# Attention transposes shifted scores, and the exponential moves to the way out of PSUM

## The diff under test

GpSimd subtracts each row's minimum from the score tile, in place, in SBUF. TensorE transposes these shifted scores, and ScalarE takes the exponential of both halves as it moves them out of PSUM. The tiles `probs` are gone, and so are ScalarE's pass over the tile in SBUF and VectorE's copy of a half. TensorE now waits for `scores_ready` ahead of every score tile and for `shifted` ahead of every transpose; GpSimd spreads v between its subtractions and loads the v of the next sequence ahead.

```diff
--- before.py
+++ after.py
@@ -550,7 +550,6 @@
         far_ends = sb("far_ends", [ROWS, 2], BF16)
         scores = [sb(f"scores{i}", [P, S]) for i in range(GT)]
         minus_max = sb("minus_max", [P, GT])
-        probs = [sb(f"probs{i}", [P, S]) for i in range(2)]
         probs_t = [sb(f"probs_t{i}", [P, KT, GT * P]) for i in range(2)]
         v_batch = sb("v_batch", [P, 2, KT, H, DH])
         v_head = [sb(f"v_head{i}", [P, KT, VW]) for i in range(2)]
@@ -567,7 +566,7 @@
         z_in = [sem(f"z_in{t}") for t in range(KT)]
         far_in, far_set, near_set = sem("far_in"), sem("far_set"), sem("near_set")
         dve_passed, pool_passed = sem("a_dve_passed"), sem("a_pool_passed")
-        qk_done, scores_ready, exp_done = sem("qk_done"), sem("scores_ready"), sem("exp_done")
+        qk_done, scores_ready, shifted = sem("qk_done"), sem("scores_ready"), sem("shifted")
         transposed = [sem(f"transposed{i}") for i in range(2)]
         copied = [sem(f"copied{i}") for i in range(2)]
         pv_done, pv_copied, back_done, inv_ready, ctx_written = (
@@ -623,14 +622,19 @@
                     pool.dma_start(v_batch[:, bass.ds(b % 2, 1)].rearrange("p o t h d -> p (o t) (h d)"),
                                    scratch["v"][bass.ds(b % B, 1)].rearrange("o p t n -> (o p) t n")).then_inc(v_in, 16)
 
-                def head_v(b, h):
-                    for slot in range(2):
-                        n = b * H + h
-
-                        wait_apart(pool, pv_done, n * 2 - 1 + slot, pool_passed)
-                        nc.gpsimd.tensor_copy(v_head[slot][:, :, 0:DH],
-                                              v_batch[:, bass.ds(b % 2, 1), :, bass.ds(h, 1), :].rearrange("p o t i d -> p (o t i) d")
-                                              ).then_inc(v_head_ready, 1)
+                def spread_v(b, h, slot):
+                    wait_apart(pool, pv_done, (b * H + h) * 2 - 1 + slot, pool_passed)
+                    nc.gpsimd.tensor_copy(v_head[slot][:, :, 0:DH],
+                                          v_batch[:, bass.ds(b % 2, 1), :, bass.ds(h, 1), :].rearrange("p o t i d -> p (o t i) d")
+                                          ).then_inc(v_head_ready, 1)
+
+                def head_of(b, h):
+                    for t in range(KT):
+                        wait_apart(pool, scores_ready, (b * H + h) * KT + t + 1, pool_passed)
+                        nc.gpsimd.tensor_scalar(scores[t % GT][:, :], scores[t % GT][:, :], minus_max[:, t % GT:t % GT + 1], None,
+                                                ALU.subtract).then_inc(shifted, 1)
+                        if t % GT == 1:
+                            spread_v(b, h, t // GT)
 
                 for slot in range(2):
                     nc.gpsimd.memset(v_head[slot][:, :, :], 0.0).then_inc(v_head_set, 1)
@@ -640,15 +644,18 @@
                 pool.wait_ge(v_head_set, 4)
                 load_v(0)
                 pool.wait_ge(v_in, 16)
-                head_v(0, 0)
+                load_v(1)
+                head_of(0, 0)
                 with pool.Fori(1, H) as h:
-                    head_v(0, h)
+                    head_of(0, h)
                 with pool.Fori(1, B) as b:
 
-                    load_v(b)
                     wait_apart(pool, v_in, b * 16 + 16, pool_passed)
+                    wait_apart(pool, v_head_ready, b * H * 2, pool_passed)
+                    load_v(b + 1)
                     with pool.Fori(0, H) as h:
-                        head_v(b, h)
+                        head_of(b, h)
+                pool.wait_ge(v_in, (B + 1) * 16)
 
             @block.tensor
             def _(pe):
@@ -658,8 +665,7 @@
                         pe.wait_ge(rows_in[slot], (h // 2 + 1) * ROW_DMAS * 16)
 
 
-                    if isinstance(n, int) and n in (2, 3):
-                        pe.wait_ge(scores_ready, n - 1)
+                    wait_count(pe, scores_ready, n - 1)
                     for c in range(S // 512):
                         far = FAR[t] if c == 0 else 0
                         ins = nc.tensor.matmul(qk_ps[t % 2][:, c, :], q_rows[slot][:, t * P:(t + 1) * P],
@@ -676,8 +682,7 @@
                 def transpose_probs(h, t, back=None):
 
                     n = h * KT + t
-                    if isinstance(n, int) and n == 0:
-                        pe.wait_ge(exp_done, 1)
+                    pe.wait_ge(shifted, n + 1)
 
 
 
@@ -688,7 +693,7 @@
                     for half in range(2):
                         for k in range(HALF):
                             kt = half * HALF + k
-                            ins = nc.tensor.transpose(pt_ps[half][:, k, :], probs[t % 2][:, kt * P:(kt + 1) * P], ident[:, :])
+                            ins = nc.tensor.transpose(pt_ps[half][:, k, :], scores[t % GT][:, kt * P:(kt + 1) * P], ident[:, :])
                         ins.then_inc(transposed[half], 1)
 
                 def products(g, slot, part):
@@ -746,17 +751,11 @@
             def _(act):
                 def exponentials(h, t):
                     n = h * KT + t
-                    act.wait_ge(scores_ready, n + 1)
-
-                    nc.scalar.activation(probs[t % 2][:, :], scores[t % GT][:, :], ACT.Exp, scale=-1.0,
-                                         bias=minus_max[:, t % GT:t % GT + 1]).then_inc(exp_done, 1)
-
-                def copy_half(h, t):
-                    n, g = h * KT + t, h * 2 + t // GT
-                    act.wait_ge(transposed[1], n + 1)
-
-                    nc.scalar.activation(probs_t[t // GT][:, HALF:KT, (t % GT) * P:(t % GT + 1) * P], pt_ps[1][:, :, :],
-                                         ACT.Copy).then_inc(copied[1], 1)
+                    for half in range(2):
+                        act.wait_ge(transposed[half], n + 1)
+
+                        nc.scalar.activation(probs_t[t // GT][:, half * HALF:(half + 1) * HALF, (t % GT) * P:(t % GT + 1) * P],
+                                             pt_ps[half][:, :, :], ACT.Exp, scale=-1.0).then_inc(copied[half], 1)
 
                 def copy_products(g):
                     act.wait_ge(pv_done, g + 1)
@@ -764,13 +763,9 @@
 
                 def head(h, first=False):
                     for t in range(KT):
-                        exponentials(h, t)
-                        if t > 0:
-                            copy_half(h, t - 1)
-                        elif not first:
-                            copy_half(h - 1, KT - 1)
                         if t % GT == 0 and not first:
                             copy_products(h * 2 + t // GT - 2)
+                        exponentials(h, t)
 
                 head(0, first=True)
                 with act.Fori(0, BH // 2 - 1) as i:
@@ -778,7 +773,6 @@
                     head(i * 2 + 2)
                 head(BH - 1)
                 groups = BH * 2
-                copy_half(BH - 1, KT - 1)
                 copy_products(groups - 2)
                 copy_products(groups - 1)
 
@@ -787,18 +781,13 @@
                 def add_positions(h, t):
                     n = h * KT + t
                     dve.wait_ge(z_in[t], (h + 1) * 16)
+                    wait_count(dve, transposed[1], n + 1 - GT)
                     wait_apart(dve, qk_done, n + 1, dve_passed)
 
                     nc.vector.tensor_tensor_reduce(
                         out=scores[t % GT][:, :], in0=qk_ps[t % 2][:, :, :].rearrange("p a k -> p (a k)"), in1=z[t][:, :],
                         scale=1.0, scalar=3.0e38, op0=ALU.add, op1=ALU.min,
                         accum_out=minus_max[:, t % GT:t % GT + 1]).then_inc(scores_ready, 1)
-
-                def copy_half(h, t):
-                    n, g = h * KT + t, h * 2 + t // GT
-                    dve.wait_ge(transposed[0], n + 1)
-                    nc.vector.tensor_copy(probs_t[t // GT][:, 0:HALF, (t % GT) * P:(t % GT + 1) * P], pt_ps[0][:, :, :]
-                                          ).then_inc(copied[0], 1)
 
                 back = back_ps[:, 0:P].rearrange("q (j v) -> q j v", v=VW)
 
```

## The program it belongs to

```
scores = q k^T / sqrt(16) + q . pos_emb + k . pos_emb      # 128 (batch, head) pairs, 1024 x 1024 each
probs  = softmax(scores, axis=-1)
ctx    = probs @ v
```

## Where the time went without the edit

| | before |
|---|---|
| median of three runs | 5099.27 us |
| the profiled execution | 5096.41 us, span 5094.7 us |
| TensorE busy | 4549.3 us (89%) |
| VectorE busy | 3591.6 us (70%) |
| ScalarE busy | 3042.2 us (60%) |
| GpSimd busy | 565.0 us (11%) |

### One profiled run, no edit

The page is one execution under the profiler, slowest core; times in us unless marked ns, Lnnn a source line. Parts: engine busy times, 40 slices in busy tenths (PEclk is TensorE's granted clock), DMA queues, the critical chain, the costliest instruction groups (busy, mean ns, idle before and its releaser), DMA issues. The chain is left out here.

```text
span 5094.7 us, 125969 instructions
## 1 busy us (share of the span) xinstructions
PE 4549.3 (89%) x46208; PEld 3564.2 (70%) x46208; DVE 3591.6 (70%) x6044; ACT 3042.2 (60%) x3872; POOL 565.0 (11%) x983
## 2 busy tenths in 40 slices
PE   7759998998999997999999999999999986888774
PEld 4449998998998985666666666666666654555553
DVE  4427776776776776888888888888888853345443
ACT  3336665665666655777777777777777741222221
POOL 0011011111101000000000000000000001132343
PEclk8867887887887788999999999999999988999987
DMA  8999999999999998999999999999999984244455
GB/s 197 224 237 388 392 382 382 387 382 376 384 384 382 379 389 244 247 253 244 256 242 254 243 254 246 244 256 242 254 243 255 244 246 159 91 151 135 149 166 174
DMA packets 1533032, 1369.70 MB, mean 269 GB/s; under 512 B 287232, under 2 KB 1365632, under 8 KB 1525056
## 3 DMA queue, kind: packets, MB, share of 16 engines
q1 hardware_dynamic: 1505920, 1214.45, 77.4%
q0 software_dynamic: 26880, 152.09, 9.3%
HBM read 736.03 MB, written 629.93 MB: 268 GB/s over the span
## 5 line engine op out<-in xcount | busy, mean ns | idle before, releaser
L519 DVE TENSOR_TENSOR z<-q_ps,units 128x1024 f32<-128x1024 f32 x928 | 1127.8, 1224 | 483.6 <-PE q_ps L448 176.7
L792 DVE CUSTOM_DVE_ANT_0 scores<-qk_ps,a_z 128x1024 f32<-128x1024 f32 x1024 | 1253.6, 1224 | 263.8 <-PE qk_ps L665 248.5
L480 ACT ACTIVATE units<-k_ps 128x1024 f32<-128x1024 f32 x928 | 975.9, 1059 | 617.9 <-PE k_ps L462 428.0
L751 ACT ACTIVATE probs<-scores,minus_max 128x1024 f32<-128x1024 f32 x1024 | 1172.4, 1145 | 51.9 <-DVE minus_max L792 51.9
L691 PE MATMUL pt_ps<-a_ident,probs 128*128 128x128 f32 x8192 | 1102.2, 278 | 1.2 <-DVE probs_t L800 0.5
L691 PEld LDWEIGHTS pt_ps<-a_ident,probs 128*128 128x128 f32 x8192 | 891.7, 141 | 158.7 <-issue 154.2
L448 PE MATMUL q_ps<-falling,queries 96*128 96x128 bf16 x7424 | 872.7, 275 | 119.3 <-DVE z L519 118.8
L462 PE MATMUL k_ps<-rising,keys 96*128 96x128 bf16 x7424 | 862.8, 273 | 45.1 <-DMA keys<-k_tiles_all 40.9
L448 PEld LDWEIGHTS q_ps<-falling,queries 96*128 96x128 bf16 x7424 | 783.7, 193 | 141.2 <-DVE z L519 132.9
L462 PEld LDWEIGHTS k_ps<-rising,keys 96*128 96x128 bf16 x7424 | 786.8, 192 | 48.4 <-issue 45.0
L758 ACT ACTIVATE probs_t<-pt_ps 128x512 f32<-128x512 f32 x1024 | 608.7, 594 | 336.1 <-PE pt_ps L691 336.1
(11 more groups left out here) (117 smaller groups left out, 3134.6 us busy)
## 6 DMA issues: line engine op xcount, KB each, us to landing
z_all<-z SPq DMA_DIRECT2D x928, 512.0 KB, 9.5
a_z<-z_all SPq DMA_DIRECT2D x640, 512.0 KB, 4.4
keys<-k_tiles_all POOLq DMA_DIRECT2D x324, 256.0 KB, 7.4
a_z<-z_all SPq DMA_DIRECT2D x128, 448.0 KB, 6.4
a_z<-z_all SPq DMA_DIRECT2D x128, 384.0 KB, 5.5
a_z<-z_all SPq DMA_DIRECT2D x128, 320.0 KB, 4.3
queries<-q_tiles_all POOLq DMA_DIRECT2D x96, 256.0 KB, 8.6
q_rows<-q_rows_all SPq DMA_DIRECT2D x768, 32.0 KB, 2.8
```

Of the source, the lines that this page charges most:

```text
L480: nc.scalar.activation(to, k_ps[step % 2].rearrange("p a c -> p (a c)").rearrange("p (k r q) -> p r q k", q=QS, r=STEPS), ACT.Copy).then_i ...
L519: nc.vector.tensor_tensor(z[step % SLOTS].rearrange("p q (c k) -> p q c k", k=QS), q_ps[step % 2].rearrange("p a (q c k) -> p (a q) c k", ...
L751: nc.scalar.activation(probs[t % 2][:, :], scores[t % GT][:, :], ACT.Exp, scale=-1.0, bias=minus_max[:, t % GT:t % GT + 1]).then_inc(exp_d ...
L792: nc.vector.tensor_tensor_reduce(out=scores[t % GT][:, :], in0=qk_ps[t % 2][:, :, :].rearrange("p a k -> p (a k)"), in1=z[t][:, :], scale= ...
```

## A guess before measuring

The prediction took TensorE to bound attention at 2.14 us a tile, so savings elsewhere counted nothing; 5099 us plus about 5 us gave 5104 us, range 5085 to 5175 us.

## Timing with the edit

New time over old: 1.1488, so slower.

The changed kernel took 5860.27 us (median of four runs, 5856.93 to 5862.87) against 5100.77 us before (that kernel had a fourth run by then): a ratio of 1.1488, 95% interval 1.1473 to 1.1502. I had forecast 5104 us, with 5175 us as the upper end.

What follows compares the result with a forecast made beforehand.

Steps and rivals of the forecast that it cites:

- TensorE bounds attention before the change: Attention stage: TensorE is busy 400.00 of 400.00 us and sets the tile time of 2.14 us.
- The savings on VectorE and ScalarE are worth nothing: Attention tile: 0.68 us of copying off VectorE and ScalarE's shorter passes don't reach the end, as neither engine sets the tile time.
- The exponential out of PSUM costs what the copy did: ScalarE, per attention tile: two passes over 512 elements out of PSUM, about 2 x 0.594 = 1.19 us.
- GpSimd's subtraction takes 0.93 to 1.66 us and so fits: GpSimd, per attention tile: four subtractions and one copy of v make at most 6.94 us against four tiles of 8.56 us.
- The latency of the added step is covered: Attention: GpSimd's step adds no latency, since TensorE makes a tile's scores two tiles ahead of its transposes.
- Two added waits on TensorE cost 0 to 40 us: TensorE, per attention tile: two more waits, conditions long met, 0 to 20 ns each, over 1024 tiles.
- the sum: Whole kernel: 5099 us plus about 5 us, giving the predicted 5104 us.
- The strongest case against: Attention: a subtraction of about 2.3 us makes GpSimd set the tile at 2.375 us, kernel about 5340 us.
- the break-even near 2.07 us: GpSimd in attention: the length of one subtraction up to which its work still fits TensorE's tile time.
- a slower form: GpSimd in attention: one of two causes named for a subtraction of about 2.3 us, a slower form of the instruction.
- VectorE in the way: GpSimd in attention: the other cause named for a subtraction of about 2.3 us, VectorE's add getting in its way.

## Review

### Why the prediction was wrong

The main cause of the slowdown is the length of GpSimd's subtraction, 2.833 us for a tile of 128 x 1024. With the copies of v, GpSimd was busy without pause and a tile took 2.880 us, against the 2.141 us before, when TensorE was the one without pause; over 1024 tiles, 1024 x 0.739 = 757 us of the measured 760 us. With the same subtraction written in GpSimd's two-tensor form, 1.893 us each, the kernel took 5103.8 us against 5100.07 us before, a ratio of 1.0006 (0.9996 to 1.0015).

- **TensorE bounds attention before the change.** Right. It was busy for 400.00 us of 400, and each of the three variants in which GpSimd stayed under 2.14 us a tile (no subtraction, half of its elements, the two-tensor form) came back to the time of before.
- **The savings on VectorE and ScalarE are worth nothing.** Right. With the subtraction left out, VectorE was busy for 245.57 us of 400 in place of 351.57, ScalarE for 215.78 in place of 312.95, and the kernel took 5098.18 us against 5096.72 us.
- **The exponential out of PSUM costs what the copy did, two passes of about 0.594 us.** Right: 595 ns a pass.
- **GpSimd's subtraction takes 0.93 to 1.66 us and so fits.** Wrong, and this is the step that failed: 2.833 us. I took the slope of GpSimd's other operations, a copy of 128 elements and memsets, and gave it to an operation that had no row in the trace. Measured alone, the copy of 1024 elements took 1.033 us, the memset 0.951 us and the subtraction of a scalar 2.850 us. The upper end, 1.53 ns an element, was no rate of the copy either: it came from a copy of 128 elements and a memset of 8, and the copy's own slope between two sizes is (1033 - 612)/512 = 0.82 ns an element.
- **The latency of the added step is covered, since TensorE makes scores two tiles ahead.** Right. With only 512 of the 1024 elements shifted (1.567 us) the step is still there, and the kernel took 5098.28 us, a ratio of 1.0003 (0.9994 to 1.0013).
- **Two added waits on TensorE cost 0 to 40 us.** The lower end holds. The kernel without the subtraction has both and lies within 8 us of the time of before; the 5 us that the sum gave them can't be told from nothing.
- **The strongest case against: a subtraction of 2.3 us would bring 5340 us.** The mechanism was the right one, and so was the break-even near 2.07 us: 1.893 us (the two-tensor form) cost nothing, 2.194 us (768 of the 1024 elements, one run) cost 103 us, 2.833 us cost 760 us. The size was too small by 0.53 us an instruction, and it was told as the exception. Of the two causes named for it, a slower form is borne out: alone, the scalar form took 2.850 us and the two-tensor form 1.893 us. VectorE in the way is none: those 2.850 us were measured while VectorE was idle for 24 us.

With the upper bound of 1.66 us only 20% under the break-even, and a rate borrowed from other operations, the range should have reached far beyond 5340 us.

The GPSIMD Engine Reference of the Trainium skill, section "Elementwise — side-by-side cycle accounting", puts the shortest loop bodies (its k ≤ 2) at 1.03 cycles an element, at 1.2 GHz thus about 0.86 ns, and the add of two tensors at about 2.6 cycles. By the first figure a tile would take about 0.9 us, by the second about 2.2 us, both estimates from that page of the Trainium skill. The copy's 0.82 ns an element agrees with the first; the subtraction of a scalar, at 2.51 ns, doesn't, and the measurement decides. The two-tensor form, with a column spread over the row as its second input, took 1.893 us and so less than the second. Section "Engine selection" of the same page of the Trainium skill calls operations with one input roughly line-rate on GpSimd; here that holds for the copy and not for the subtraction of a scalar.

### What to carry to other kernels

Work that moves to an engine with idle time is free only up to the pace of the bound engine, so the duration of the new instruction is the first question, and here it was the whole one. If no row shows that operation at that size, a copy's or a memset's rate on the same engine doesn't stand in for it: measure the instruction alone first, or give the forecast a tail as wide as the doubt. And look at the columns of the engines in a stretch of the stage: the one that is full sets the time, and as long as it stays full, relief for any other is worth nothing: here 106 us of 400 taken off VectorE bought nothing.

### What the runs showed of the hardware

GpSimd's subtraction of a scalar of each partition costs about 2.51 ns an element and 0.28 us beside: 602, 922, 1557 and 2850 ns for 128, 256, 512 and 1024 elements of fp32. Each of these four is one instruction, measured with VectorE idle. With a constant in the scalar's place it took 2767 ns in the same stretch. The form with two tensors, the second one a column spread over the row, took 1893 ns for the same subtraction, a third less than the scalar form, and the copy 1033 ns. Why the scalar form is the slowest isn't settled by these runs.

Neither form of the subtraction changed noticeably beside VectorE's adds, which read PSUM and SBUF: 2833 against 2850 ns for the scalar form, 1893 against 1893 ns for the two-tensor form. VectorE's add was unchanged as well, 1225 against 1224 ns.
